# One queue for the solved systems, and the value tiles ahead of the second half of the gates

### What is the reference?

```python
# first sublayer: gated delta rule, 16 key heads, 32 value heads, width 128
def step(S, inp):
    q_t, k_t, v_t, b_t, d_t = inp
    Sk = jnp.einsum('bhi,bhipj->bhpj', k_t, S)
    dv = b_t[..., None] * (v_t - Sk)
    upd = jnp.einsum('bhi,bhpj->bhipj', k_t, dv)
    S = S * d_t[:, :, None, :, None] + upd
    o = jnp.einsum('bhi,bhipj->bhpj', q_t, S)
    return (S, o)
...
out = out * rms * norm_w
out = out.reshape(Bq, Tq, VD) * jax.nn.silu(z)        # the gates: z = x W_z
y = jnp.einsum('btd,cd->btc', out, W_out)
...
# fifth sublayer: cross attention on 16 contexts of 1500 rows
v = (encoder_hidden_states @ Wv).reshape(B, S_enc, N_KV_HEADS, HEAD_DIM)   # the value tiles
```

### Which lines change?

The 14 value tiles that stood behind the second half of the gates are moved ahead of it, for TensorE and ScalarE alike, so that all 22 stand between the halves. Both halves of the solved systems are returned by the sync engine's queue, the second behind the first.

```diff
     TILES = SOLVE_TILES
-    FILLS = range(PAIRS, 2 * PAIRS), range(2 * PAIRS, TILES)
+    FILLS = range(PAIRS, TILES), ()
...
             sp.dma_start(k.scratch_t[half].rearrange("b m r c -> m b (r c)"),
                          flat(tsys[half * SYS:(half + 1) * SYS])).then_inc(s.t_out[half], 16)
         return_systems(sp, 0)
+        return_systems(sp, 1)
...
             for x in FILLS[q]:
                 made.evict(act, x, TILES)
-        return_systems(act, 1)
```

### What does the profiler show before the change?

How to read it: one execution, slowest core, us unless ns; L and a number is a source line. 1 busy time by engine, 2 the same in 40 slices (tenths; PEclk the granted TensorE clock), 3 DMA queues, 4 the chain that set the end, 5 groups by cost and what they waited for, 6 DMA issues and landing times. The chain is left out here.

```text
span 3374.9 us, 44903 instructions
## 1 busy us (share of the span) xinstructions
PE 2965.1 (88%) x14908; PEld 2203.2 (65%) x14908; DVE 1893.8 (56%) x2952; ACT 1160.8 (34%) x1900; POOL 1207.5 (36%) x962
## 2 busy tenths in 40 slices
PE   6989998998989878859767859999999999999768
PEld 4548646653954564439433338888888888888665
DVE  5755865575666542222465537665656666666451
ACT  2232232223323221111122325555555545555330
POOL 1304232331423130023032446565655555554110
PEclk9899999999999989969878979999999999999979
DMA  1250043015003316668335221122212222221100
GB/s 41 69 147 8 13 122 95 14 55 149 20 21 111 106 57 279 269 226 302 135 112 177 84 101 62 62 83 62 77 63 71 74 65 72 72 77 44 38 39 11
DMA packets 256698, 311.13 MB, mean 92 GB/s; under 512 B 84560, under 2 KB 191008, under 8 KB 250672
## 3 DMA queue, kind: packets, MB, share of 16 engines
q1 hardware_dynamic: 195760, 193.44, 17.8%
q10 hardware_dynamic: 55920, 77.12, 7.1%
q0 software_dynamic: 4800, 37.63, 3.1%
HBM read 237.62 MB, written 73.29 MB: 92 GB/s over the span
## 5 line engine op out<-in xcount | busy, mean ns | idle before, releaser
L2248 POOL TENSOR_TENSOR gx_krms_sb<-gx_kmean_sb,minus_half_sb 125x4 f32<-125x4 f32 x192 | 193.8, 1009 | 439.8 <-DVE gx_kmean_sb L2295 439.8
L2116 PE MATMUL gx_ps_k<-ga_wk_sb,ga_piece_sb 128*125 128x512 f32 x1152 | 319.6, 416 | 7.6 <-PEq L1802 6.6
L2139 PE MATMUL gx_ps_s<-gx_khalf_sb,gx_qhalf_sb 128*112 128x500 f32 x1152 | 297.8, 404 | 28.5 <-issue 17.3
L2169 PE MATMUL gx_ps_o<-gx_pT_sb,gx_val_sb 125*128 125x224 f32 x1536 | 314.6, 355 | 0.1
L2309 DVE TENSOR_REDUCE gx_negmax_sb<-gx_ps_s 112x1 f32<-112x1500 f32 x128 | 220.2, 1720 | 155.2 <-PE gx_ps_s L2139 155.1
L2169 PEld LDWEIGHTS gx_ps_o<-gx_pT_sb,gx_val_sb 125*128 125x128 f32 x1536 | 280.7, 190 | 0.4 <-ACT gx_pT_sb L2195 0.3
L2139 PEld LDWEIGHTS gx_ps_s<-gx_khalf_sb,gx_qhalf_sb 128*112 128x112 f32 x1152 | 197.7, 178 | 82.4 <-issue 24.1
L2268 POOL TENSOR_TENSOR gx_khalf_sb<-gx_kT_sb,gx_khalf_sb 128x1500 fp32r<-128x1500 f32 x64 | 217.0, 3391 | 81.4 <-ACT gx_khalf_sb L2235 81.4
L2116 PEld LDWEIGHTS gx_ps_k<-ga_wk_sb,ga_piece_sb 128*125 128x125 f32 x1152 | 207.8, 190 | 46.8 <-issue 6.9
L473 PE MATMUL gv_psv<-gv_wv_sb,gv_vraw_sb 128*128 128x512 f32 x480 | 225.7, 618 | 14.2 <-ACT gv_vstage_sb L481 12.1
L2293 DVE TENSOR_REDUCE gx_kssq_sb<-gx_ksq_sb 125x4 f32<-125x512 f32 x192 | 131.6, 685 | 186.5 <-ACT gx_ksq_sb L2204 185.0
(11 more groups left out here) (324 smaller groups left out, 5778.7 us busy)
## 6 DMA issues: line engine op xcount, KB each, us to landing
gx_val_sb<-values_hbm SPq DMA_DIRECT2D x64, 768.0 KB, 4.7
values_hbm<-gv_vstage_sb ACTq DMA_DIRECT2D x120, 256.0 KB, 2.1
ca_kv_sb<-c_ctx SPq DMA_DIRECT2D x16, 1536.0 KB, 10.7
ca_kvT_sb<-c_ctxT SPq DMA_DIRECT2D x16, 1500.0 KB, 15.2
ga_raw_sb<-x_ctxT SPq DMA_DIRECT2D x48, 500.0 KB, 5.4
gv_vraw_sb<-c_pieces ACTq DMA_DIRECT2D x60, 256.0 KB, 2.7
values_hbm<-fm_vstage_sb ACTq DMA_DIRECT2D x44, 256.0 KB, 2.4
scratch_q<-gq_qT_sb SPq DMA_DIRECT2D x8, 896.0 KB, 3.6
```

The costliest lines, as they stand in the source:

```text
L2116: last = nc.tensor.matmul(ps_k[0:KT, tile % 2, :], piece[:, slot, a, c, lo:lo + KT], wk[:, b, c, :], start=((c, a, b) == terms[0]), stop=( ...
L2139: last = nc.tensor.matmul(ps_s[0:PT, b, 0:KS], qhalf[:, j, of_q, 2 * h:2 * h + 2, :], khalf[:, h // 2 % 2, of_k, b * KS:(b + 1) * KS], sta ...
L2169: last = nc.tensor.matmul(ps_o[:, 0, 0:2 * PT], val[0:KT, h // 2 % 2, x, :], pT[:, x], start=(x == 0), stop=(x == NKT - 1))
L2248: nc.gpsimd.tensor_tensor(krms[:, tile % 2], kmean[:, tile % 2], k.minus_half[0:KT, 0:4], ALU.pow)\
```

### How long did it take before?

| what | before |
|---|---|
| time, median of 3 runs | 3387.16 us |
| lowest and highest of the 3 | 3377.94, 3389.99 us |
| the profiled execution: its own time | 3377.04 us |
| the profiled execution: span of the trace | 3374.9 us |
| mean granted TensorE clock, share of full speed | 0.938 |
| busy: PE, DVE, ACT, POOL | 2965.1, 1893.8, 1160.8, 1207.5 us |

### What did the forecast say?

The late return of the second half was taken to end each solve; 0.5 + 9.2 + about 1.1 from 219.8 gave 230.6, 7 earlier, so four groups at 6 to 7 took 3387 to 3361 us, range 3349 to 3377.

### Faster or slower?

Faster: a run takes 1.4% less time than it did.

The changed kernel takes 3338.77 us (median of 4 runs, 3332.76 to 3344.51) where the kernel before takes 3387.4 (4 runs beside it). The ratio is 0.9856, with a 95% interval of 0.9841 to 0.9871: 1.4% faster, about 48.6 us. That is 12 a group and nearly twice what was forecast.

The account below looks back on a forecast made before the run.

Parts of the forecast that it names:

- the late second return ends each solve: End of each solve: ScalarE issues the second half only at 231.47, output part begins at 237.53; the change removes 10.8.
- one queue suffices: Return of solved systems: one queue alone can fill the 16 DMA engines, two halves behind each other taking about 9.2.
- The forecast for the gates: Value tiles end at 213.3, eight gate products at 227.2, the last Silu near 228, leaving some 2 us of slack.
- The feared slow case: Two halves on one queue at half pace take 18.5; barrier near 240, each group loses about 2.5, time 3397.
- the price of the return: Packets of the solved systems: one half takes 0.654 x 7 = 4.6 on a single queue, two halves about 9.2.
- the sum: First solve: return from 219.8, plus 0.5, 9.2 of packets and about 1.1, puts the output part at 230.6, not 237.53.
- the time to the first packet and the time behind the last: Around the return's packets: 0.5 to the first packet and about 1.1 from the packets to the barrier's end.
- The stores to scratch: Ahead of the return: they land a little earlier without value stores, so it starts near 219.8 rather than 220.66.
- one group stood for four: The first solve's gain, 7 earlier than 237.53, was carried to four groups at 6 to 7 each, about 26.
- the output part starts with the same idle TensorE behind it: Start of the output part: no work is removed, only waiting, and TensorE is as idle ahead of it as before.

### Why was the prediction right in its mechanism and wrong in its size?

The main cause of the 48.6 us is the wait between the end of a solve and the start of the output part: 22.9 on average before, 13.2 after, 38.6 over four groups. It fell because the second half of the solved systems is now asked for right behind the first, no longer 10.8 later and behind ScalarE's value tiles, and because no value store runs beside or behind it. Nearly all of the rest is TensorE's clock in the output part, 9.0 over four groups. The forecast was 26 in all, 6 to 7 a group.

Right: that the late second return ends each solve. With the value tiles moved alone ScalarE issued it 11.5 after the first solve's end rather than 15.2, the mean wait fell to 17.35 and the kernel was 0.56% faster. The value stores stood close behind, though: with the queue changed alone, both halves asked for at once but the value tiles still last, the last value store ended the part, the wait was 19.2 and the kernel only 0.21% faster. Both halves of the change were needed. Right too: one queue suffices. With the value tiles moved and the second half issued equally early on ScalarE's own queue the wait was 13.4 and the time 0.9878 of its kernel before, where one queue gave 0.9856. So it was the moment of the issue, and not the queue, that cost. The forecast for the gates held as well: the last Silu was put about 11.8 behind the solve's end and ended 12.1 behind it, ahead of the barrier. The feared slow case, two halves on one queue at half the pace, did not come.

The forecast failed in three terms.

First, the price of the return. One half was taken as 4.6, a DMA share of 0.654 times a stretch of 7. That stretch also held the last value store (3760 packets and 0.66 MB, where a return alone is 3612 and 0.40). With the value tiles moved alone, one half's return stands by itself. Its queue in that kernel from 226 to 233 us:

```profile
q10 hardware_dynamic: 3612, 0.40, 50.7%
```

The share times 7 is 3.55, so about 1.0 of the 4.6 was the store. The share also counts packets that run side by side on one engine, so it can exceed 1. Stretches of the same return (the last three columns are the granted clock, the DMA share and GB/s):

```profile
227.00:227.50 0.50, 0.00 (x0) 0.00 (x0) 0.00 (x0) 0.00 (x0) 0.00 (x0) 1.00 0.00 0
227.50:230.00 2.50, 0.00 (x0) 0.00 (x0) 0.00 (x0) 0.00 (x0) 0.00 (x0) 0.86 1.04 128
230.00:230.50 0.50, 0.00 (x0) 0.00 (x0) 0.00 (x0) 0.00 (x0) 0.00 (x0) 0.50 1.38 122
230.50:231.00 0.50, 0.00 (x0) 0.00 (x0) 0.00 (x0) 0.00 (x0) 0.00 (x0) 0.50 0.50 42
231.00:232.00 1.00, 0.00 (x0) 0.00 (x0) 0.00 (x0) 0.00 (x0) 0.00 (x0) 0.50 0.00 0
```

One half is through in at most 3.5, not 4.6. From the issue to the output part two halves took 9.4 in the first solve of the changed kernel where the sum had 10.8. The packets took about 6.9 and not 9.2; against that the time to the first packet and the time behind the last, which the sum put at 0.5 and 1.1 without a source, were about 1.0 and 1.5. The stores to scratch took back another 0.4: they took 4.0 where the sum had 3.55. The wait came to 13.2 on average instead of the 14.35 of the sum: 1.1 a group.

Second, one group stood for four. The sum was made on the first solve, whose wait of 21.3 was the shortest; the mean was 22.9. That is 1.6 a group. The cut of 6.9 that the first solve gave was also rounded down to 6.5, another 0.4.

Third, "the output part starts with the same idle TensorE behind it" was wrong. Ahead of the first output part TensorE stood idle for 7.3 before and for 1.9 after, because the gate products now run until just before the barrier. The prediction's own sum had this in it: with gate products until 227.2 and the output part from 230.6, TensorE would stand idle for 3.4, not 7.3. The granted clock in the first 7 of the output part was 0.56 to 0.72 before and 1.00 after, and the part went from a mean of 94.2 to 91.9: 2.2 a group. This was tested: with four gate products a group left out, TensorE idle for 10.1 ahead of the first output part and the wait unchanged at 13.3, the clock fell to about 0.7, the output part took 93.9, and the kernel took 0.9895 of its kernel before against 0.9856. The kernel before with products added at the end of TensorE's work kept the clock in one group of four, and there the part took 91.92 against 93.53 in the others.

The sum per group is 6.5 + 0.4 + 1.6 + 1.1 + 2.2 = 11.9 with the terms unrounded, or 47.6 for four. The measured interval, 0.9841 to 0.9871 of 3387.4, is 44 to 54. The second term and half of the third were open to see in the trace of the kernel before: the wait of every group is one row, and so is the clock of the 7 us behind each barrier.

### What carries over to other kernels?

An instruction that issues a transfer waits in its engine's order like any other, so a transfer that ends a stage belongs on a queue that has nothing left to do, or ahead of work that does not need it; and work that shares the DMA engines with it belongs in front. When a stage's filling work is put in order, let TensorE's part come last: here products that ran up to shortly before the barrier kept the clock for the part behind it, and were worth more in place than removed. Sum over every pass of a loop, and take the time of a transfer from where its packets begin and end, not from a share times a stretch.

### What did the runs show of the hardware that was not expected?

The granted clock takes two levels in the finer stretches, 0.50 and 1.00 of full speed (1.2 and 2.4 GHz), with mixtures of them in stretches that hold a change: with the value tiles moved alone, 230.00 to 232.00 above shows 0.50 while TensorE stood idle. The Trainium skill has the same two levels in "TensorE: Matmul & The Clock Gate", section "What's actually happening", with the lower one as the idle state, and this trace agrees with both.

How the clock answers to short idle times stays open. In the changed kernel TensorE stood idle for 1.5 to 2.1 ahead of the output parts and the clock stayed at 1.00 in all four groups; with products added at the end of TensorE's work in the kernel before, the clock fell behind the barrier in the first three groups, after 2.7, 2.1 and 2.7 of idle time, yet it held in the fourth, after 2.5.

The share of DMA time is a sum of packet times and passes 1: 1.38 in the half microsecond shown above. There the packets of the return, pieces of 112 bytes, overlap on an engine, so summed packet time can overstate how long a transfer lasts. Over the whole return the two came out nearly alike (3.55 summed, at most 3.5 elapsed), because its share stood below 1 at its start and end.
